# The last graph layer's features: gathered in the merge from a table of their own

## The chip, the cores and the metric

The kernel runs on one core of one Trainium2 chip. Time is device time in microseconds (us) of one launch of the whole program, as the median of several runs. The core's engines are TensorE (PE, with its weight load PEld), VectorE (DVE), ScalarE (ACT), GpSimd (POOL) and SyncE (SP), which work side by side and wait for one another on semaphores; 16 DMA engines move the data. SP and GpSimd issue the transfers spoken of here. A gather with row numbers in a tile (an indirect DMA) is issued by GpSimd.

## The reference

3125 nodes with 256 features and 50,000 edges go through four graph networks, each added to its input and normalized. The change touches only the last one, attention with four heads:

```python
def head(w1, bb1, w2, bb2, a1, aab1, a2, aab2):
    feats = jnp.maximum(x @ w1 + bb1, 0.0) @ w2 + bb2          # [3125, 64]
    x_cat = jnp.concatenate([feats[row], feats[col], elem[:, None]], axis=1)
    hid = jnp.maximum(x_cat @ a1 + aab1, 0.0)                  # [50000, 129]
    e1 = (hid @ a2 + aab2)[:, 0]
    e1 = jax.nn.leaky_relu(e1, negative_slope=0.2)
    w = jnp.exp(e1 - jnp.max(e1))
    pooled = jax.ops.segment_sum(w[:, None] * feats[col], row, num_segments=n)
    row_sum = jax.ops.segment_sum(w, row, num_segments=n) + 1e-10
    return pooled / row_sum[:, None]
h = jax.vmap(head)(W1, b1, W2, b2, A1, ab1, A2, ab2)           # 4 heads
```

The product x_cat @ a1 splits into a part of the row node, a part of the column node and a part of the edge's length, so the kernel works the first two out once per node (129 numbers x 4 heads = 516, called AW) and adds them per edge. The features themselves are 64 x 4 = 256 numbers per node (PF).

## The kernel before

Edges have been sorted by their row node into 416 slots of 128 edges (one edge per partition); all edges of a slot belong to one tile of 125 nodes. The last layer is a sequence of stages, each with a barrier of all engines at its end.

`att_nodes` (from L1680) makes the tables, tile by tile (25 tiles of 125 nodes). PE computes, DVE keeps the row part on the chip (RT, in three bf16 parts), ACT copies the column part (516 numbers, L1788) and the features (256 numbers, L1789) from PSUM into a buffer CB (two in turn), and SP writes it to the table `att_col` in DRAM, 772 numbers a row (L1720). Before ACT refills a CB buffer it waits for the write of two tiles ago (L1786).

`open_list` reads the sorted list: IX (column node of each edge), TI (tile of each slot), LC and so on.

`att_scores` (from L1913) makes four scores per edge, in 52 groups of ROWC = 8 slots. Per slot:
- GpSimd gathers 128 rows of `att_col` by IX into one of eight buffers of C (L1969), after waiting that DVE has used the slot eight back (L1967) and that the features in it have been written out (L1968).
- PE adds up the row part and the length's part by six matmuls (L2045) with a one-hot matrix S (`as_st`) that DVE makes once per group (L1981); four PSUM buffers in turn. At the head of a group PE loads eight tile numbers into registers (L2036).
- DVE adds PSUM and gathered rows (L1990, called add) into one of four buffers Y, then takes the maximum with 0 and multiplies by a2 (L1997, called weighing); both of the weighing's inputs lie in SBUF.
- ACT sums the 129 numbers of each head (L2024, four per slot), and copies eight slots' scores away (L2028).
- SP loads the targets (L1934) and lengths (L1937) two groups ahead, and per pair of slots writes the features, columns AW on of C, to `spill` in DRAM, in slot order (L1947).

`att_weights` turns the scores into weights WA.

`att_merge` (from L2088) sums weighted features by node, in 104 groups of RING = 4 slots, with two sets of buffers. SP loads a group's features from `spill` into F, 512 KB, when DVE and ACT have both finished with the group two back (L2104). ACT copies the group's weights (L2172) and multiplies the features of two heads of the four (L2177, eight instructions); DVE multiplies the other two heads in one instruction (L2133, called product). Both of its inputs lie in SBUF. DVE makes a one-hot matrix (L2126, also two SBUF inputs), PE multiplies it with the products (L2191, one matmul per slot), and DVE adds the result into the node tile's sums (L2147, four per group; the tile numbers are loaded into registers by L2138). The order on DVE is: product of group n, four adds of group n-1, one-hot of group n+1.

`att_out` and `store` divide, add, normalize and write out.

Of the kernel before, what the change touches and what calls it, by code (L numbers as in the profile page):

```python
# [14 lines left out]
F32 = mybir.dt.float32  # L15
# [8 lines left out]
P = 128  # L24
NODES = 3125
# [105 lines left out]
def gnn_kernel(nc, A, out):  # L131
# [13 lines left out]
        "att_col": dram("att_col", [NODES, AW + PF], F32),  # L145
        "spill": dram("spill", [SLOTS * P, PF], F32),
# [1533 lines left out]
def att_nodes(nc, A, T, K, PS, RT):  # L1680
# [9 lines left out]
    with nc.sbuf_tensor("an_w1", [P, PH, 2, D], F32) as W1, nc.sbuf_tensor("an_w2", [P, PH, 2, P], F32) as W2, \  # L1690
# [10 lines left out]
        def _(sp):  # L1701
# [16 lines left out]
            for t in range(TILES):  # L1718
                sp.wait_ge(s_cb, t + 1)
                sp.dma_start(T["att_col"][t * TN:(t + 1) * TN, :], CB[0:TN, t % 2, :]).then_inc(s_out[t % 2], 16)  # L1720
            sp.wait_ge(s_vo, 16 * PARTS)
            for h in range(2):
                sp.wait_ge(s_out[h], 16 * ((TILES + 1 - h) // 2))
# [27 lines left out]
        def _(act):  # L1751
# [21 lines left out]
            for j in range(NST):  # L1773
# [8 lines left out]
                for i in range(ST):  # L1782
                    t = j * ST + i
                    act.wait_ge(s_full[3], 9 * j + 4 + i + 1)
                    if t >= 2:
                        act.wait_ge(s_out[t % 2], 16 * (t // 2))  # L1786
# [114 lines left out]
def att_edges(nc, A, T, K, PS, RT):  # L1901
    with nc.sbuf_tensor("ae_ix", [P, SLOTS], I32) as IX, nc.sbuf_tensor("ae_lc", [P, SLOTS], F32) as LC, \
# [5 lines left out]
        with nc.sbuf_tensor("ae_sums", [P, TILES, PW], F32) as OUT:  # L1908
            att_merge(nc, T, K, PS, LC, TI, WA, OUT)
# [3 lines left out]
def att_scores(nc, A, T, K, PS, RT, IX, TI, WA):  # L1913
# [6 lines left out]
    s_c, s_spill = [n_(f"col{k}") for k in range(ROWC)], [n_(f"spilt{k}") for k in range(ROWC // 2)]  # L1920
    HB3 = 2 * ATT
    spill = T["spill"].rearrange("(g k p) n -> g p k n", k=2, p=P)
    lo = T["lo3"].rearrange("(g c) n -> g (c n)", c=ROWC)
    ew = T["ew3"].rearrange("(g c) k n -> g k c n", c=ROWC)
    with nc.sbuf_tensor("as_c", [P, ROWC, AW + PF], F32) as C, nc.sbuf_tensor("as_y", [P, RING, AW], F32) as Y, \
# [4 lines left out]
        def _(sp):  # L1930
# [12 lines left out]
            def keep(n, h, turn):  # L1943
                for k in range(0, ROWC, 2):
                    sp.wait_ge(s_c[k], 16 * (n + 1))
                    sp.wait_ge(s_c[k + 1], 16 * (n + 1))
                    sp.dma_start(spill[bass.ds(n * (ROWC // 2) + k // 2, 1), :, :, :].rearrange("a p k n -> (a p) k n"),  # L1947
                                 C[:, k:k + 2, AW:]).then_inc(s_spill[k // 2], 16)

            def keep_on(n, h, turn):  # L1950
                sp.wait_ge(s_st, n + 1)
                targets(n + 2, h)
                keep(n, h, turn)
                sp.wait_ge(s_sum, ROWC * (n + 3))
                lengths(n + 2, h)
            in_turn(sp, keep_on, NROW - 2)
            for n in (NROW - 2, NROW - 1):
                keep(n, 0, 0)
            for k in range(ROWC // 2):
                sp.wait_ge(s_spill[k], 16 * NROW)  # L1960
# [127 lines left out]
def att_merge(nc, T, K, PS, LC, TI, WA, OUT):  # L2088
# [9 lines left out]
    spill = T["spill"].rearrange("(g k p) n -> g p k n", p=P, k=RING)  # L2098
# [181 lines left out]
```

## Time and profile before

| | us |
|---|---|
| median of 3 runs (6605.99 to 6614.65) | 6609.76 |
| profiled execution | 6601.2 |
| its span, first to last instruction | 6599.2 |
| score stage, first gather to the end of the window | 5262.9 to 6027 |
| merge, first load to the end of the window | 6043.85 to 6526 |

The profile shows one execution. Its page gives busy time by engine over the whole span: PE 56%, DVE 53%, POOL 35%, ACT 25%. Such shares mix stages with different limits, so what follows is read by stage. Idle time in front of an instruction is put down to whatever released it; "issue" is time in which it waited for nothing that the profile shows. Durations of one instruction are in ns.

### The profile page before, as it was taken

What the parts mean: (1) busy time and instruction counts of PE and PEld (TensorE: products, weight loads), DVE (VectorE), ACT (ScalarE), POOL (GpSimd) and SP (SyncE); (2) the same over time, 40 slices, a digit from 0 to 9 for tenths busy, and PEclk for the clock granted to TensorE, in tenths of its full rate; (3) what the DMA queues carried; (4) which work ended last, traced back from release to release, by engine and by line L of the source; (5) the groups of instructions that cost most, each with busy time, mean ns of one, the idle gap of its engine ahead of it and who ended that gap; (6) DMA issues with size and microseconds to landing.
All of it is one profiled execution on the core that took longest, in us unless ns stands there. A gap on an engine that the chain in (4) does not pass through costs nothing. (4 is left out here: it accounts for less than half of the span.)

```text
span 6599.2 us, 90101 instructions
## 1 busy us (share of the span) xinstructions
PE 3681.0 (56%) x24239; PEld 2648.1 (40%) x24240; DVE 3514.5 (53%) x5907; ACT 1671.8 (25%) x7012; POOL 2321.5 (35%) x2087
## 2 busy tenths in 40 slices
PE   1111111679764111057777787999988766654553
PEld 1111100457542111045655555666656534433432
DVE  3444438443353999967775342222223377776665
ACT  0000001111111111057774000000002376765442
POOL 3777760546520000056661243333210055552000
PEclk9999999989887555578888898999999877777886
DMA  6333320223313111066663333222121299995333
GB/s 215 57 64 57 60 18 1 86 82 113 89 34 139 30 30 25 20 176 192 193 191 64 110 100 107 67 86 77 51 81 37 74 307 316 312 305 190 114 115 115
DMA packets 530151, 741.72 MB, mean 112 GB/s; under 512 B 195389, under 2 KB 425545, under 8 KB 529030
## 3 DMA queue, kind: packets, MB, share of 16 engines
q1 hardware_dynamic: 286550, 400.05, 19.0%
q0 software_dynamic: 156544, 306.91, 17.3%
q10 hardware_dynamic: 86960, 33.59, 1.9%
q8 instruction: 47, 0.77, 0.0%
q14 instruction: 50, 0.41, 0.0%
HBM read 618.64 MB, written 121.48 MB: 112 GB/s over the span
## 5 line engine op out<-in xcount | busy, mean ns | idle before, releaser
L1092 POOL DMA_INDIRECT ge_g<-gat_src,ge_ix x444 | 420.5, 947 | 1222.0 <-PEq L1197 950.0
L373 POOL DMA_INDIRECT counts<-val,idx x392 | 650.0, 1658 | 232.4 <-issue 130.0
L558 PE MATMUL ps<-dc_c,dg_tab 128*128 128x384 f16 x2500 | 693.8, 330 | 49.6 <-DMA dg_tab<-tab 41.5
L559 PE MATMUL ps<-dc_c,dg_tab 128*128 128x256 f16 x2500 | 686.5, 275 | 0.0
L994 DVE CUSTOM_DVE_ANT_0 gm_junk<-gm_ab,gm_mask 128x3200 bf16<-128x3200 f32 x200 | 684.5, 3488 | 0.0
L1969 POOL DMA_INDIRECT as_c<-att_col,ae_ix x416 | 422.3, 1015 | 676.4 <-POOLq L123 347.7
L2045 PE MATMUL ps<-ae_rt,as_st 128*128 x2496 | 456.0, 352 | 304.5 <-DVE as_y L1990 258.4
L1219 PE MATMUL ps<-ge_m,ge_s 128*128 128x260 f32 x1776 | 496.9, 446 | 185.4 <-ACT ge_m L1190 180.3
L2024 ACT ACTIVATE as_j<-as_y 128x129 f32<-128x129 f32 x1664 | 493.7, 298 | 231.2 <-DVE as_y L1997 228.0
L352 PE MATMUL ps<-ones,same 128*128 128x1 bf16 x3136 | 124.6, 165 | 762.9 <-DVEq L323 762.9
L1398 POOL DMA_INDIRECT list<-rec,addr x392 | 387.2, 988 | 422.0 <-POOLq L123 235.2
L1219 PEld LDWEIGHTS ps<-ge_m,ge_s 128*128 128x128 f32 x1776 | 392.6, 225 | 267.9 <-DVE gat_sums L1141 184.7
L2045 PEld LDWEIGHTS ps<-ae_rt,as_st 128*128 128x128 bf16 x2496 | 299.8, 120 | 460.4 <-issue 360.1
L558 PE MATMUL ps<-gin_c,gin_tab 128*128 128x384 f16 x1500 | 421.2, 332 | 63.5 <-DVEq L666 63.5
L622 POOL DMA_INDIRECT list<-rec,addr x392 | 408.7, 1042 | 132.6 <-issue 132.6
L1190 ACT ACTIVATE ge_m<-ge_g,ge_m 128x64 f32<-128x64 f32 x1776 | 431.9, 333 | 9.1
L352 PEld LDWEIGHTS ps<-ones,same 128*128 128x128 bf16 x3136 | 110.3, 104 | 766.5 <-DVEq L323 766.5
L559 PE MATMUL ps<-gin_c,gin_tab 128*128 128x256 f16 x1500 | 413.6, 277 | 0.0
L969 PE MATMUL ps<-ident,gm_c 128*128 128x128 f16 x625 | 70.6, 311 | 602.0 <-DMA gm_c<-counts 602.0
L2191 PE MATMUL ps<-aw_m,aw_s 128*128 128x260 f32 x832 | 269.7, 481 | 234.2 <-DVE aw_m L2133 187.8
L1990 DVE TENSOR_TENSOR as_y<-ps,as_c 128x516 f32<-128x516 f32 x416 | 288.0, 693 | 209.0 <-DMA as_c<-att_col,ae_ix 109.0
L558 PEld LDWEIGHTS ps<-dc_c,dg_tab 128*128 128x128 f16 x2500 | 247.4, 99 | 218.0 <-issue 30.9
(314 smaller groups left out, 6831.1 us busy)
## 6 DMA issues: line engine op xcount, KB each, us to landing
gin_c<-counts SPq DMA_DIRECT2D x75, 800.0 KB
dc_c<-counts SPq DMA_DIRECT2D x75, 800.0 KB, 4.7
spill<-as_c SPq DMA_DIRECT2D x208, 256.0 KB, 5.8
aw_f<-spill SPq DMA_DIRECT2D x104, 512.0 KB
rows<-src_row SPq DMA_DIRECT2D x49, 512.0 KB, 4.2
rows<-dst_row SPq DMA_DIRECT2D x49, 512.0 KB, 5.2
counts<-zeros SPq DMA_DIRECT2D x25, 800.0 KB, 14.9
gm_c<-counts ACTq DMA_DIRECT2D x25, 800.0 KB, 4.8
```

What stands on the lines that cost most here:

```text
L373: pool.indirect_dma_start(out=T["counts"], out_offset=bass.IndirectOffsetOnAxis(ap=IX[:, h, k:k + 1], axis=0), in_=VA[:, h, k:k + 1], in_o ...
L558: pe.matmul(ps[:, 0:HALF], w, C[:, q, s % ST, 0:HALF], start=first, stop=end, skip_group_check=True)
L559: m = pe.matmul(ps[:, 512:512 + REST], w, C[:, q, s % ST, HALF:SW], start=first, stop=end, skip_group_check=True)
L622: pool.indirect_dma_start(out=T["list1"], out_offset=bass.IndirectOffsetOnAxis(ap=K["addr1"][:, c:c + 1], axis=0), in_=K["rec1"][:, c, :], ...
L994: done.append(ch.run(dve.tensor_tensor_reduce(out=J[:, q % 2, :], in0=AB[:, q, :], in1=MK[:, h, :], scale=1.0, scalar=-FAR, op0=ALU.subtra ...
L1092: pool.indirect_dma_start(out=G[:, n % 2, k, :], out_offset=None, in_=T["gat_src"], in_offset=bass.IndirectOffsetOnAxis(ap=IX[:, c:c + 1], ...
L1190: act.activation(o[:, q * HID:(q + 1) * HID], x[:, q * HID:(q + 1) * HID], ACT.Copy, scale=M[:, h, k, 1, GB + q:GB + q + 1]).then_inc(s_ma, 1)
L1219: m = pe.matmul(PS[q][:, 512 * b:512 * b + GB + HB], S[:, h, k, :], M[:, h, k, b, :], start=k % 2 == 0, stop=k % 2 == 1)
L1398: pool.indirect_dma_start(out=T["list3"], out_offset=bass.IndirectOffsetOnAxis(ap=K["addr3"][:, c:c + 1], axis=0), in_=K["rec3"][:, c, :], ...
L1969: pool.indirect_dma_start(out=C[:, k, :], out_offset=None, in_=T["att_col"], in_offset=bass.IndirectOffsetOnAxis(ap=IX[:, c:c + 1], axis=0 ...
L2024: act.activation(J[:, k % 2, q, :], Y[:, k % RING, q * ATT:(q + 1) * ATT], ACT.Copy, accum_out=E[:, h, k * PH + q:k * PH + q + 1]).then_in ...
L2045: m = pe.matmul(o, S[:, h, k, :], RT[:, j, bass.ds(tiles[k], 1), u].rearrange("p a w -> p (a w)"), start=j == 0, stop=j == PARTS - 1)
```

## The change

The table `att_col` is split: `att_col` keeps the 516 numbers for the scores, and a new table `att_ft` holds the 256 features. The gather of the score stage takes rows of `att_col` alone (2064 bytes in place of 3088). The features are no longer written to `spill`; the merge gathers them by the same row numbers IX from `att_ft`, one gather on GpSimd per slot, in place of SP's load per group.

```diff
-        "att_col": dram("att_col", [NODES, AW + PF], F32),
-        "spill": dram("spill", [SLOTS * P, PF], F32),
+        "att_col": dram("att_col", [NODES, AW], F32),
+        "att_ft": dram("att_ft", [NODES, PF], F32),
@@ att_nodes
-                sp.dma_start(T["att_col"][t * TN:(t + 1) * TN, :], CB[0:TN, t % 2, :]).then_inc(s_out[t % 2], 16)
+                sp.dma_start(T["att_col"][t * TN:(t + 1) * TN, :], CB[0:TN, t % 2, 0:AW]).then_inc(s_out[t % 2], 16)
+                sp.dma_start(T["att_ft"][t * TN:(t + 1) * TN, :], CB[0:TN, t % 2, AW:]).then_inc(s_out[t % 2], 16)
...
-                        act.wait_ge(s_out[t % 2], 16 * (t // 2))
+                        act.wait_ge(s_out[t % 2], 32 * (t // 2))
@@ att_scores
-    with nc.sbuf_tensor("as_c", [P, ROWC, AW + PF], F32) as C, ...
+    with nc.sbuf_tensor("as_c", [P, ROWC, AW], F32) as C, ...
-            def keep(n, h, turn):
-                for k in range(0, ROWC, 2):
-                    sp.wait_ge(s_c[k], 16 * (n + 1))
-                    sp.wait_ge(s_c[k + 1], 16 * (n + 1))
-                    sp.dma_start(spill[bass.ds(n * (ROWC // 2) + k // 2, 1), :, :, :].rearrange("a p k n -> (a p) k n"),
-                                 C[:, k:k + 2, AW:]).then_inc(s_spill[k // 2], 16)
-
-            def keep_on(n, h, turn):
+            def rows_on(n, h, turn):
                 sp.wait_ge(s_st, n + 1)
                 targets(n + 2, h)
-                keep(n, h, turn)
                 sp.wait_ge(s_sum, ROWC * (n + 3))
                 lengths(n + 2, h)
...
                 if c >= ROWC:
                     pool.wait_ge(s_used, c + 1)
-                    pool.wait_ge(s_spill[k // 2], 16 * (c // ROWC))
@@ att_merge
-        @block.sync
-        def _(sp):
-            def load(n, h):
-                sp.dma_start(F[:, h, :, :], spill[bass.ds(n, 1), :, :, :].rearrange("a p k n -> (a p) k n")).then_inc(s_f[h], 16)
-            def turn_on(n, h, turn):
-                sp.wait_ge(s_md, n + 1)
...
-                sp.wait_ge(s_ma, RING * (PH - VH) * (n + 1))
...
-                load(n + 2, h)
+        @block.gpsimd
+        def _(pool):
+            for c in range(SLOTS):
+                n, k = c // RING, c % RING
+                if n >= 2:
+                    pool.wait_ge(s_md, n - 1)
+                    pool.wait_ge(s_ma, (PH - VH) * (c - 2 * RING + 1))
+                pool.indirect_dma_start(out=F[:, n % 2, k, :], out_offset=None, in_=T["att_ft"],
+                                        in_offset=bass.IndirectOffsetOnAxis(ap=IX[:, c:c + 1], axis=0)).then_inc(s_f[n % 2], 16)
...
-                dve.wait_ge(s_f[h], 16 * (turn + 1))
+                dve.wait_ge(s_f[h], 16 * RING * (turn + 1))
...
-                act.wait_ge(s_f[h], 16 * (turn + 1))
+                act.wait_ge(s_f[h], 16 * RING * (turn + 1))
```

`s_md` counts DVE's products (one per group), `s_ma` ACT's (two per slot).

## Rows read from the trace of the kernel before

**Rows 1.** Busy time by stretch: us from:to, length, then each engine's busy us
```profile
5262.00:6027.00 765.00, 455.95 (x2496) 299.79 (x2496) 544.35 (x884) 526.93 (x3381) 422.33 (x416) 0.76 0.91 305
6050.00:6526.00 476.00, 269.72 (x832) 184.95 (x832) 303.11 (x626) 230.60 (x930) 0.00 (x0) 0.83 0.38 112
```

**Rows 2.** DMA queues, 5262 to 6027: packets, MB, share of 16 engines
```profile
q0 software_dynamic: 33280, 164.46, 63.0%
q1 hardware_dynamic: 65648, 68.76, 27.9%
```

**Rows 3.** Line L1969, the gather of the scores: ns min/median/max, waits, landing
```profile
L1969 POOL DMA_INDIRECT as_c<-att_col,ae_ix x416: 940/946/1514, 5262.9 to 6013.0; - x139
...
  DMA spill<-as_c: 84.5, 45
...
DMA to landing us min/median/max: 5.3/6.1/7.4
```

**Rows 4.** Groups by line, 5262 to 6027: busy us, mean ns, idle before, releasers
```profile
L2024 ACT ACTIVATE as_j<-as_y 128x129 f32<-128x129 f32 x1664 | 493.7, 298 | 231.2 <-DVE as_y L1997 228.0 <-ACT as_j L2024 1.4 <-issue 0.4
L2045 PE MATMUL ps<-ae_rt,as_st 128*128 x2496 | 456.0, 352 | 304.5 <-DVE as_y L1990 258.4 <-issue 31.9 <-DVE as_st L1981 13.6
L1969 POOL DMA_INDIRECT as_c<-att_col,ae_ix x416 | 422.3, 1015 | 676.4 <-POOLq L123 347.7 <-DVE as_y L1990 158.2 <-issue 86.1
...
L1990 DVE TENSOR_TENSOR as_y<-ps,as_c 128x516 f32<-128x516 f32 x416 | 288.0, 693 | 209.0 <-DMA as_c<-att_col,ae_ix 109.0 <-ACT as_j L2024 60.5 <-PE ps L2045 35.8
```

**Rows 5.** Groups by line, 6048 to 6526
```profile
L2172 ACT ACTIVATE aw_m<-ae_w 128x16 f32 x104 | 22.4, 216 | 227.5 <-DMA aw_f<-spill 223.6 <-PE ps L2191 3.9
```

**Rows 6.** Timeline of the merge: start us, us, what, [idle before <-releaser]
```profile
6043.85 10.41 SPq L2104 DMA_DIRECT2D aw_f<-spill  x4
...
6051.61 0.69 DVE L2133 TENSOR_TENSOR aw_m<-aw_f,aw_m 128x512 f32<-128x512 f32 x1
...
6203.40 0.69 DVE L2133 TENSOR_TENSOR aw_m<-aw_f,aw_m 128x512 f32<-128x512 f32 x1
...
6207.22 0.69 DVE L2126 TENSOR_TENSOR aw_s<-iof,ae_lc 128x512 f32<-128x512 f32 x1
...
6517.29 0.69 DVE L2133 TENSOR_TENSOR aw_m<-aw_f,aw_m 128x512 f32<-128x512 f32 x1
```

**Rows 7.** DMA queue of gathers, 2824 to 3536
```profile
q0 software_dynamic: 35520, 118.24, 59.2%
```

**Rows 8.** DMA queue of SP, 6048 to 6526
```profile
q1 hardware_dynamic: 54055, 53.67, 37.6%
```

**Rows 9.** The page's group of an earlier layer's gather (2080 bytes a row)
```profile
L1092 POOL DMA_INDIRECT ge_g<-gat_src,ge_ix x444 | 420.5, 947 | 1222.0 <-PEq L1197 950.0
```

**Rows 10.** Line L1092, the same gather
```profile
DMA to landing us min/median/max: 3.5/3.8/8.6
```

**Rows 11.** Timelines of DVE and GpSimd in the score stage
```profile
5280.46 1.30 DVE L1997 SCALAR_TENSOR_TENSOR as_y<-as_y,as_a 128x516 f32<-128x516 f32 x2
...
5281.06 1.51 POOL L1969 DMA_INDIRECT as_c<-att_col,ae_ix  x1 [0.30 <-issue]
...
5309.32 0.94 POOL L1969 DMA_INDIRECT as_c<-att_col,ae_ix  x1 [4.99 <-DMA spill<-as_c]
...
5309.42 0.69 DVE L1997 SCALAR_TENSOR_TENSOR as_y<-as_y,as_a 128x516 f32<-128x516 f32 x1
```

**Rows 12.** Who waited for whom, 5040 to 5262: us, times, longest
```profile
ACT an_cb L1788 <- DMA att_col<-an_cb: 46.4, 15, 4.6
```

**Rows 13.** DMA, 5050 to 5250: busy tenths in 40 slices, and SP's queue
```profile
DMA  1333100002332000003331000023320000033324
...
q1 hardware_dynamic: 3387, 10.49, 16.2%
```

**Rows 14.** Line L2036, PE's register loads in the score stage
```profile
L2036 PEldq FUSED_REGOPS  x442: 46/146/157, 5263.3 to 6002.6; - x148
...
L2036 PEldq TENSOR_LOAD <-ae_ti x52: 587/618/1142, 5262.7 to 5999.6; - x52
```

More of the change, by code:

```diff
@@ L1908, in att_edges @@
         with nc.sbuf_tensor("ae_sums", [P, TILES, PW], F32) as OUT:
-            att_merge(nc, T, K, PS, LC, TI, WA, OUT)
+            att_merge(nc, T, K, PS, IX, LC, TI, WA, OUT)
             att_out(nc, T, K, OUT)
@@ L1919, in att_scores @@
     s_lo, s_ew = [n_(f"lo{h}") for h in range(2)], [n_(f"ew{h}") for h in range(2)]
-    s_c, s_spill = [n_(f"col{k}") for k in range(ROWC)], [n_(f"spilt{k}") for k in range(ROWC // 2)]
+    s_c = [n_(f"col{k}") for k in range(ROWC)]
     HB3 = 2 * ATT
-    spill = T["spill"].rearrange("(g k p) n -> g p k n", k=2, p=P)
     lo = T["lo3"].rearrange("(g c) n -> g (c n)", c=ROWC)
     ew = T["ew3"].rearrange("(g c) k n -> g k c n", c=ROWC)
-    with nc.sbuf_tensor("as_c", [P, ROWC, AW + PF], F32) as C, nc.sbuf_tensor("as_y", [P, RING, AW], F32) as Y, \
+    with nc.sbuf_tensor("as_c", [P, ROWC, AW], F32) as C, nc.sbuf_tensor("as_y", [P, RING, AW], F32) as Y, \
             nc.sbuf_tensor("as_j", [P, 2, PH, ATT], F32) as J, nc.sbuf_tensor("as_lo", [P, 2, ROWC * P], BF16) as LO, \
@@ L1941, in _ @@
                 lengths(h, h)
-            def keep(n, h, turn):
-                for k in range(0, ROWC, 2):
-                    sp.wait_ge(s_c[k], 16 * (n + 1))
-                    sp.wait_ge(s_c[k + 1], 16 * (n + 1))
-                    sp.dma_start(spill[bass.ds(n * (ROWC // 2) + k // 2, 1), :, :, :].rearrange("a p k n -> (a p) k n"),
-                                 C[:, k:k + 2, AW:]).then_inc(s_spill[k // 2], 16)
-            def keep_on(n, h, turn):
+            def rows_on(n, h, turn):
                 sp.wait_ge(s_st, n + 1)
                 targets(n + 2, h)
-                keep(n, h, turn)
                 sp.wait_ge(s_sum, ROWC * (n + 3))
                 lengths(n + 2, h)
[L1956 to L1960, printed above, removed]
+            in_turn(sp, rows_on, NROW - 2)
+            for h in range(2):
+                sp.wait_ge(s_lo[h], 16 * (NROW // 2))
+                sp.wait_ge(s_ew[h], 16 * (NROW // 2))
         @block.gpsimd
@@ L2085, in att_weights, with att_merge @@
     sem.clear()
-def att_merge(nc, T, K, PS, LC, TI, WA, OUT):
+def att_merge(nc, T, K, PS, IX, LC, TI, WA, OUT):
     sem = Semaphores(nc)
@@ L2097, in att_merge @@
     VW = VH * PO
-    spill = T["spill"].rearrange("(g k p) n -> g p k n", p=P, k=RING)
     with nc.sbuf_tensor("aw_f", [P, 2, RING, PF], F32) as F, nc.sbuf_tensor("aw_m", [P, 2, RING, PW], F32) as M, \
             nc.sbuf_tensor("aw_s", [P, 2, RING, P], F32) as S, nc.Block() as block:
-        @block.sync
-        def _(sp):
-            def load(n, h):
-                sp.dma_start(F[:, h, :, :], spill[bass.ds(n, 1), :, :, :].rearrange("a p k n -> (a p) k n")).then_inc(s_f[h], 16)
-            def turn_on(n, h, turn):
-                sp.wait_ge(s_md, n + 1)
-                sp.sem_inc(s_taken3, 1)
-                sp.wait_ge(s_ma, RING * (PH - VH) * (n + 1))
-                sp.sem_inc(s_taken3, 1)
-                load(n + 2, h)
-            for h in range(2):
-                load(h, h)
-            in_turn(sp, turn_on, SG - 2)
-            for h in range(2):
-                sp.wait_ge(s_f[h], 16 * (SG // 2))
+        @block.gpsimd
[7 more added lines that the diff above has]
+                                        in_offset=bass.IndirectOffsetOnAxis(ap=IX[:, c:c + 1], axis=0)).then_inc(s_f[n % 2], 16)
         @block.vector
```

2 lines of the change are left out of this document (1 added, 1 removed).

## The prediction

> **What bounds the kernel now.** The windows by stage come first, because the change touches three stretches that run one after another. In the score stage (5262 to 6027 us) the DMA engines are 0.91 busy at 305 GB/s, and no compute engine is: per slot of 128 edges (416 slots) DVE has 544.35 / 416 = 1.31 us, ACT 1.27 and PE 1.10, where a slot takes 765 / 416 = 1.84 [rows 1]. The queue view says whose bytes these are: the gathers hold 63.0% of the 16 DMA engines, SP's queue 27.9% [rows 2]. The gather's own rows show what this does: a gather lands 6.1 us after its issue, and GpSimd sat 84.5 us waiting for a spill write, since a slot's buffer is free only when its features have been written out [rows 3]. The grouped lines say who pays: DVE's add waits 109.0 us for gathered rows, ACT waits 228.0 us for DVE, PE 258.4 us for DVE [rows 4]. So the end of this stage is set by memory traffic and the buffers it holds, and the reader should see that three compute engines and GpSimd would all fit into about 1.3 us per slot.
>
> In the merge (6050 to 6526 us) DMA is at 0.38 and DVE, the busiest engine, at 303 of 476 us [rows 1]. ACT waits 223.6 us for the loads of features, the largest wait there [rows 5], but that is not what sets the pace: DVE's product for a group of four slots starts at 6203.40, its next one-hot at 6207.22 with the next product right behind, and in between DVE loads registers and adds four times. The first and the last of 104 products start at 6051.61 and 6517.29: 465.7 / 103 = 4.52 us per group [rows 6]. The merge is DVE's own chain of issue and adds, with GpSimd wholly idle.
>
> **The change, part by part.**
>
> Score stage, removed: 208 spill writes (52 groups of 8 slots, one write per pair) and a third of the gather's bytes (3088 to 2064 per row). Their waits go too, both GpSimd's for the write and SP's for the gather. What is left for the DMA engines: a gather of 2080-byte rows stands in the trace of an earlier layer (2824 to 3536 us). Its queue took 59.2% of 712 us x 16 engines for 444 x 128 rows, 118.7 ns a row [rows 7], so 53248 rows x 0.1187 / 16 = 395 us. SP's queue keeps 52 loads of targets and of lengths: its 27.9% x 765 = 213 us, less 53248 spill rows at the 53 ns that a 1024-byte row takes in the merge (37.6% x 478 x 16 / 54055) [rows 8], 176 us, leaves 37. Together 432 us: DMA is no longer last. A gather then lands as that one does, 3.8 us after issue [rows 10]. Eight slots of buffer are 10 us of work, so landing is hidden.
>
> What is late next is GpSimd, which issues one gather per slot. One takes 0.946 us, then 0.30 us pass (the bracket in the timeline), 1.25 in all [rows 3, 11]. But 415 intervals at 1.25 hold only when nothing stretches one. The gather that started at 5281.06, 0.6 us into two of DVE's weighing instructions (as_y times as_a, both in SBUF; they ended at 5281.76), took 1.51, ending 0.8 us after DVE let go; one that started 0.1 us before such an instruction took 0.94, and DVE's instruction kept its 0.69 [rows 11]. The mean of 1.015 says what that cost in the stage, 0.069 per gather, with DVE busy in 544 of 765 us [rows 1, 4]. In a stage of about 570 us DVE is busy 1.34 times as densely, so 0.093: 1.25 + 0.093 = 1.34. From above: a weighing instruction covers 0.69 of every 1.25 us, 0.55 of the starts, and a start at a random point of it waits for what is left less 0.13 us (as at 5281.06: 0.70 left, 0.57 waited), 0.227 us in the mean: 1.25 + 0.125 = 1.375. I take 1.355. From below, DVE's 1.31 per slot holds anyway. The stage: 415 x 1.355 = 562, plus what follows the last gather's start, 14.0 us now (6013.0 to 6027) less 2.3 for the earlier landing, 12: 574 against 764. **Minus 190.** Ends: 1.31 throughout gives 556 (minus 208); the far end is PE's, under the rivals (minus 116).
>
> SP in that stage loses four issues per group and its waits on the gathers; its loads of targets and lengths now go out earlier. I cost this at nothing: each has a group of 10 us to land, and no wait on lengths shows among DVE's and PE's rows [rows 4].
>
> Here the Trainium skill ("SBUF — State Buffer", Who interferes with whom) has a rule: a DVE instruction with two SBUF inputs contends with a GpSimd instruction that reads SBUF, and whichever starts first blocks the other. The gather of 5281.06 agrees for the one direction [rows 11]. By the rule as written the gather would hold DVE as well, which the 0.69 us instruction at 5309.42, inside a gather, denies; its time is the last rival below.
>
> Merge, moved: 104 loads by SP of 512 KB, off any path, become 416 gathers on GpSimd of 128 rows of 1024 bytes. No trace row shows such a gather. Issue: I take 0.946 + 0.30, since the gathers of 3088 bytes have a median of 0.946 and those of 2080 a mean of 0.947 [rows 3, 9]. Four are 5.0 us per group, more than DVE's 4.52: **GpSimd becomes last.** On top come DVE's one-hot and product, 0.69 us and two SBUF inputs each, back to back today from 6207.22 on [rows 6]. The stages lock: with the last gather of a group issued at time 0, it lands 2.85 later (3.8 - 0.95), ACT's copy of the weights takes 0.3, so DVE's product covers 3.3 to 4.0 and, after about 0.9 of register loads and four adds at 0.65, its one-hot starts near 7.6. The gathers start at 0.3, 1.55, 2.8, 4.05, and 5.3, 6.55, 7.8: one start falls in the one-hot, 0.3 to 0.4 us. I take 5.3 per group; ends 5.0 and, with both instructions hit for 0.56, 6.1. The sum: 104 x 5.3 = 551, plus landing past the last issue 2.55, ACT 0.45, and from the last product to the stage's end 8.7 as now (6517.29 to 6526): 563, against 482 now (6043.85 to 6526) [rows 1, 6]. **Plus 81** (plus 50 to plus 164).
>
> The new waits: GpSimd waits before a gather for DVE's product of two groups back and for ACT's products of the same slot. Behind it on GpSimd are only the next gathers; for these wait ACT's copy of the weights, then DVE. The product of group n ends 2.85 + 0.3 + 0.8 = about 4.0 us after its last gather's issue, and the first gather of n+2 is due after the 5.0 to 5.3 us in which n+1 is issued: 1 us in hand. DMA load is 53248 rows at 53 to 119 ns, 176 to 396 us of some 550.
>
> Feature table, added: per node tile one write of 125 rows of 3088 bytes becomes two, of 2064 and 1024. ACT waited 15 of 25 times, 46.4 us, for the write to free its buffer [rows 12]. The DMA share in its slices is never above 0.3 while these writes run, which is what 5 of 16 engines give, so 25 rows go through each; a row takes 16.2% x 200 us x 16 / 3387 = 153 ns [rows 13]. Bytes stay; priced as 119 + 53 ns, the two come to 19 ns more per row, 0.47 us per write. 15 x 0.5 = **plus 8** (0, if price goes by bytes alone, to 15, if SP's second issue adds as much again). The ten other tiles hide it behind PE and ACT.
>
> **Sum:** -190 + 81 + 8 = -101. The profiled execution's time was 6601.2 (span 6599.2 plus 2.0); that gives 6500. The median of the three runs lies 8.6 above it, so the forecast is 6509.
>
> **Rivals.**
> *No stretching, 1.25 in both.* For: the earlier layer's 444 gathers have a mean of 0.947, so there next to none is stretched [rows 9]. Then the scores stand at DVE's 1.31 (-208), the merge at 5.0 (+50), nodes +5: -153, 6457.
> *PE keeps the score stage.* Granted clock there is 0.76 of full, thus about half the time at the lower level of 1.2 GHz [rows 1]. At that level six matmuls of 258 columns are 1.29 us; eight slots, with PE's register loads at the head of a group (0.62 + 8 x 0.146 = 1.8 us [rows 14]), come to 12.1: 52 x 12.1 + 19 for filling and emptying = 648, -116. Then -116 + 81 + 8 = -27: 6583. Against: PE waited for DVE 258.4 us, and was 456 of 765 us busy [rows 1, 4].
> *Slower: the refill loop of the merge.* Two buffers of four slots: the first gather of n+2 waits for the product of n. If the last gather lands L after issue, the loop of two groups is (L - 0.95) + 1.2 + 5.0, and it decides from L = 4.75 on. L was 5.3 to 7.4 in the score stage, under 0.91 DMA load [rows 1, 3], and up to 8.6 in the earlier layer [rows 10]. At 7.4 a group takes 6.3, with 0.3 of stretching 6.6: +216; -190 + 216 + 8 = +34, 6644. At 8.6, about 6705. It outweighs the scores' gain from about L = 6.7. Against: the DMA load is about half here, and 3.8 was the median with the gather's queue at 59.2% [rows 7, 10].
> *GpSimd holds DVE.* A gather in progress would keep a one-hot or a product waiting to its end: a one-hot and a product each wait up to 0.95: 4.52 + 1.9 = 6.4 per group, +196, thus +14: 6624. The row of 5309.42 speaks against it [rows 11]. (This is the Trainium skill's rule of "SBUF — State Buffer" in its other direction.)
>
> **How the numbers follow.** Forecast 0.54 (6470 to 6555 by itself), no stretching 0.20, PE 0.13, refill loop 0.09, DVE held 0.04. The range 6440 to 6605 takes in the first three and leaves out about 0.13. A change below 0.2% (13 us) can't be told from none here. Faster 0.86 (the first three, less a tail), same 0.05 (PE case at its worst, DVE held at its mildest), slower 0.09.
>
> **What would show it.** Score stage near 574 us with DMA near 0.75, the gather landing in 4 us, GpSimd's idle time before a gather put to issue, its mean above 1.015; ACT's and PE's waits for DVE shrunk. Merge near 562 us; DVE waiting at the product for ACT's weights and ACT for gathers; GpSimd without waits for DVE or ACT between gathers. Wrong if a gather of 1024 bytes takes other than 0.95 us, if GpSimd waits in the merge for DVE, or if PE's row in the scores has next to no idle time.

## The result and the profile after

The changed kernel takes 6464.8 us (median of 4 runs, 6460.15 to 6468.63) against 6612.2 (4 runs) of the kernel before: ratio 0.9777, 95% interval 0.9760 to 0.9794. The forecast was 6509 and the range 6440 to 6605. Profiled execution against profiled execution it is 6468.6 against 6601.2, 132.6 us less.

Where the time went, read from the starts of each stage's first and last instruction:

| stretch | before | after | difference | forecast |
|---|---|---|---|---|
| up to the first score gather | 5262.9 | 5262.3 | -0.6 | +8 |
| first score gather to first load or gather of the merge | 780.95 | 567.0 | -214 | -190 |
| from there to the last add | 481.2 | 562.5 | +81.3 | +81 |
| the rest | | | +0.7 | 0 |

The windows of the two stages after (from:to, length, busy us and count of PE, PE's weight load, DVE, ACT and POOL, then PE's clock, DMA share and GB/s); they answer to [rows 1]:

```profile
5262.00:5811.00 549.00, 380.86 (x2496) 281.02 (x2496) 529.73 (x884) 514.29 (x3381) 406.45 (x416) 0.82 0.76 226
5829.00:6393.00 564.00, 308.91 (x832) 212.39 (x832) 319.83 (x625) 232.31 (x936) 414.18 (x416) 0.76 0.34 97
```

In the score stage nearly the same busy time of DVE and ACT (529.73 and 514.29 us) now fills 549 us, not 765: DVE is 0.96 busy. DMA fell from 0.91 to 0.76. The merge has become longer than DVE's 320 us of work by a wide margin, and POOL, idle there before, is busy for 414.

The score stage's queues (packets, MB, share of the 16 engines) and its groups by line, which answer to [rows 2] and [rows 4]:

```profile
q0 software_dynamic: 33280, 109.93, 67.5%
q1 hardware_dynamic: 9036, 14.22, 8.8%
```
```profile
L2014 ACT ACTIVATE as_j<-as_y 128x129 f32<-128x129 f32 x1664 | 492.4, 298 | 28.5 <-DVE as_y L1987 26.7 <-issue 0.7 <-ACT as_j L2014 0.2
L1959 POOL DMA_INDIRECT as_c<-att_col,ae_ix x416 | 406.5, 977 | 474.0 <-POOLq L123 344.8 <-issue 110.0 <-DVE as_y L1980 19.2
L2035 PE MATMUL ps<-ae_rt,as_st 128*128 x2496 | 380.9, 323 | 165.2 <-DVE as_y L1980 103.6 <-issue 47.9 <-DVE as_st L1971 13.6
L1980 DVE TENSOR_TENSOR as_y<-ps,as_c 128x516 f32<-128x516 f32 x416 | 284.2, 688 | 9.6 <-ACT as_j L2014 4.8 <-PE ps L2035 3.3 <-DMA as_c<-att_col,ae_ix 0.7
```

DVE's wait for gathered rows went from 109.0 to 0.7 us and ACT's for DVE from 228.0 to 26.7. GpSimd's gather has a mean of 977 ns (1015 before). Its idle time between gathers is 129.2 us (110.0 under issue, 19.2 put to DVE), and 415 x 0.30 = 124.5 of that is the pause that follows every gather. So it waits for a free slot for only some 5 us: GpSimd's own chain fills this stage as fully as DVE's work does.

The merge by line and the last lines of its gather's own view; the wait of ACT answers to [rows 5]:

```profile
L2097 POOL DMA_INDIRECT aw_f<-att_ft,ae_ix x416 | 414.2, 996 | 139.8 <-issue 85.6 <-ACT aw_m L2159 44.7 <-SPq L2089 6.8
L2108 DVE TENSOR_TENSOR aw_s<-iof,ae_lc 128x512 f32<-128x512 f32 x104 | 74.6, 717 | 0.2 <-DVE ae_sums L2103 0.2
L2115 DVE TENSOR_TENSOR aw_m<-aw_f,aw_m 128x512 f32<-128x512 f32 x104 | 72.0, 692 | 35.4 <-ACT aw_m L2154 32.0
L2154 ACT ACTIVATE aw_m<-ae_w 128x16 f32 x104 | 22.4, 216 | 312.5 <-DMA aw_f<-att_ft,ae_ix 164.6 <-issue 147.9
```
```profile
L2097 POOL DMA_INDIRECT aw_f<-att_ft,ae_ix x416: 942/946/1467, 5829.3 to 6375.5; - x139
```

The gather of 1024 bytes a row has the same median, 946 ns, as that of 3088 bytes [rows 3]. 415 intervals in 546.2 us are 1.316 each, 5.27 us per group. GpSimd's idle time before them (85.6 + 44.7, and 2.7 put to DVE) is 133 us, of which 415 x 0.30 = 125 is the pause that follows every gather: it waits for almost nothing, and DVE and ACT wait for it. The timeline shows the shape of one group (start us, us, what, [idle before <-releaser]):

```profile
6101.50 0.95 POOL L2097 DMA_INDIRECT aw_f<-att_ft,ae_ix  x1 [0.30 <-issue]
...
6102.56 0.69 DVE L2108 TENSOR_TENSOR aw_s<-iof,ae_lc 128x512 f32<-128x512 f32 x1
6102.75 1.31 POOL L2097 DMA_INDIRECT aw_f<-att_ft,ae_ix  x1 [0.30 <-issue]
6103.53 0.69 DVE L2115 TENSOR_TENSOR aw_m<-aw_f,aw_m 128x512 f32<-128x512 f32 x1 [0.28 <-ACT aw_m L2154]
...
6107.81 0.69 DVE L2108 TENSOR_TENSOR aw_s<-iof,ae_lc 128x512 f32<-128x512 f32 x1
6108.11 1.21 POOL L2097 DMA_INDIRECT aw_f<-att_ft,ae_ix  x1 [0.30 <-issue]
```

DVE's one-hots start 5.25 us apart. The gather of 6102.75 started 0.19 us into one of them and took 1.31 instead of 0.95; so did the one of 6108.11, 0.30 into the next, with 1.21. DVE's own instructions, inside which these started, kept their 0.69. It goes the other way when the two start together:

```profile
5856.62 0.76 DVE L2108 TENSOR_TENSOR aw_s<-iof,ae_lc 128x512 f32<-128x512 f32 x1
5856.66 0.94 POOL L2097 DMA_INDIRECT aw_f<-att_ft,ae_ix  x1 [0.30 <-issue]
```

This gather started 0.04 us into the one-hot, was not stretched, and the one-hot took 0.76. Of the 94 gathers that start inside a one-hot in this trace, 59 start in its first 0.04 us and keep their 0.95, while the one-hot takes 0.72 to 0.76. Those that start later are stretched (at 0.04 itself it goes either way), to 1.44 at 0.05 us, 1.31 at 0.19 and 1.02 at 0.49. A few hundredths of a microsecond thus decide whether a gather costs half a microsecond more.

### The profile page after: what moved, and what is told of

It is laid out like the page before. It is cut to its first block and busy times, and to the rows that moved or that the text cites. A ratio compares the mean times of both kernels' runs of the same rounds, so it can differ in the third digit from the quotient of the medians.

```text
span 6466.6 us, 88906 instructions
## 1 busy us (share of the span) xinstructions
PE 3643.2 (56%) x24239; PEld 2656.4 (41%) x24240; DVE 3510.5 (54%) x5907; ACT 1660.1 (26%) x7012; POOL 2721.6 (42%) x2503
## 5 line engine op out<-in xcount | busy, mean ns | idle before, releaser
L1092 POOL DMA_INDIRECT ge_g<-gat_src,ge_ix x444 | 420.6, 947 | 1219.3 <-PEq L1197 947.3
L1959 POOL DMA_INDIRECT as_c<-att_col,ae_ix x416 | 406.5, 977 | 474.0 <-POOLq L123 344.8
L2014 ACT ACTIVATE as_j<-as_y 128x129 f32<-128x129 f32 x1664 | 492.4, 298 | 28.5 <-DVE as_y L1987 26.7
L2035 PE MATMUL ps<-ae_rt,as_st 128*128 x2496 | 380.9, 323 | 165.2 <-DVE as_y L1980 103.6
L2097 POOL DMA_INDIRECT aw_f<-att_ft,ae_ix x416 | 414.2, 996 | 139.8 <-issue 85.6
L2173 PE MATMUL ps<-aw_m,aw_s 128*128 128x260 f32 x832 | 308.9, 536 | 277.5 <-ACT aw_m L2159 277.5
L2035 PEld LDWEIGHTS ps<-ae_rt,as_st 128*128 128x128 bf16 x2496 | 281.0, 113 | 265.0 <-issue 179.9
L2173 PEld LDWEIGHTS ps<-aw_m,aw_s 128*128 128x128 f32 x832 | 212.4, 268 | 373.5 <-ACT aw_m L2159 331.0
```

The costliest lines, as they stand in the source:

```text
L1092: pool.indirect_dma_start(out=G[:, n % 2, k, :], out_offset=None, in_=T["gat_src"], in_offset=bass.IndirectOffsetOnAxis(ap=IX[:, c:c + 1], ...
L2014: act.activation(J[:, k % 2, q, :], Y[:, k % RING, q * ATT:(q + 1) * ATT], ACT.Copy, accum_out=E[:, h, k * PH + q:k * PH + q + 1]).then_in ...
L2035: m = pe.matmul(o, S[:, h, k, :], RT[:, j, bass.ds(tiles[k], 1), u].rearrange("p a w -> p (a w)"), start=j == 0, stop=j == PARTS - 1)
L2097: pool.indirect_dma_start(out=F[:, n % 2, k, :], out_offset=None, in_=T["att_ft"], in_offset=bass.IndirectOffsetOnAxis(ap=IX[:, c:c + 1], ...
L2173: pe.matmul(PS[k][:, 512 * h:512 * h + PW], S[:, h, k, :], M[:, h, k, :], start=True, stop=True).then_inc(s_mg, 1)
```

## Experiments

Each kernel is the changed one with the edit shown. Experiments 1 to 6 are one run each, experiments 7 to 9 five. Beside each stands the kernel before on the same chip: one run in experiments 1 to 4, the median of nine from 5 on. "After" is the changed kernel. It was profiled a second time beside experiment 8, and is called after-again there; the two traces show how far one kernel's own executions differ.

**1 and 2. What the two removals in the score stage are worth apart.** Experiment 1 lets the scores gather rows of 3088 bytes again (features at the end), without the writes; the merge still gathers from the table of its own.

```
-        "att_col": dram("att_col", [NODES, AW], F32),
+        "att_col": dram("att_col", [NODES, AW + PF], F32),
...
-    with nc.sbuf_tensor("as_c", [P, ROWC, AW], F32) as C, ...
+    with nc.sbuf_tensor("as_c", [P, ROWC, AW + PF], F32) as C, ...
```

> The changed kernel, but the score stage gathers rows of 772 numbers again (3088 bytes); the spill writes stay away and the merge still gathers from its own table (its features are written twice to DRAM). Theory A (the stage was held by the DMA engines' sum, and either half of it taken away is enough to let DVE set the pace): the gathers alone ask 53248 rows x 145 ns / 16 = 482 us, with SP's loads 519, under DVE's 535; DMA share near 0.93, score stage (first gather to the window's end) 550 to 580 us, against 549 with narrow rows. Rival B (the width of the gather was what mattered): stage above 650. Merge unchanged at 564 in both.

Experiment 2 keeps the narrow gather and writes 1024 bytes per edge out as before (the first columns of the slot, which nobody reads).

```
+            def keep(n, h, turn):
+                for k in range(0, ROWC, 2):
+                    sp.wait_ge(s_c[k], 16 * (n + 1))
+                    sp.wait_ge(s_c[k + 1], 16 * (n + 1))
+                    sp.dma_start(spill[...], C[:, k:k + 2, 0:PF]).then_inc(s_spill[k // 2], 16)
...
+                    pool.wait_ge(s_spill[k // 2], 16 * (c // ROWC))
```

> The changed kernel with the spill writes back in the score stage (the first 256 of the 516 gathered numbers, same sizes, same waits of SP and GpSimd; nothing reads them). Theory A by the sum: 395 + 176 + 37 = 608 us of DMA, more than DVE's 535, so DMA is last again at a share of 0.9 or more: stage 620 to 680. Rival B (width of the gather): stage stays below 570. Together with the run of the wide gather this splits the 214 us of the stage.

Measured: 6494.4 (before 6607.5) and 6580.8. First the score window of experiment 1 and its landing, then the same of experiment 2:

```profile
5281.00:5831.00 550.00, 378.74 (x2496) 280.48 (x2496) 529.62 (x884) 514.37 (x3381) 407.32 (x416) 0.82 0.93 325
...
DMA to landing us min/median/max: 4.4/5.5/7.6
```
```profile
5261.00:5924.00 663.00, 410.50 (x2496) 288.56 (x2496) 540.61 (x886) 525.95 (x3381) 424.82 (x416) 0.79 0.90 270
...
DMA to landing us min/median/max: 3.9/4.6/7.0
```

The wide gather alone puts the DMA share at 0.93 and the landing at 5.5 us, and the stage is as short as in after (550 against 549 us): its gathers run from 5281.7 to 5817.2, 535.5 us against 534.6. The writes alone cost 114 us at a share of 0.90. So the bytes of the gather are worth nothing once the writes are gone, and a DMA share of 0.9 is harmless by itself. Both kernels move the same bytes, 178.8 MB. The queues of experiment 1, then of experiment 2, tell them apart:

```profile
q0 software_dynamic: 33280, 164.46, 82.7%
q1 hardware_dynamic: 9036, 14.22, 10.0%
```
```profile
q0 software_dynamic: 33280, 109.93, 58.5%
q1 hardware_dynamic: 65756, 68.76, 31.0%
```

With the wide gather the two queues hold 92.7% of 550 us, 510 us of the 16 DMA engines, which fits beside DVE's 530. With the writes they hold 89.5% of 663 us, 593 us, more than DVE has. In the kernel before it was 90.9% of 765, 695 us [rows 2]. The expectation's sum of DMA work (519 and 608 us) said just this. So two causes are not told apart here. One is the DMA engines' work, which alone accounts for at least 593 - 549 = 44 of the 114 us, an estimate. The other is that the writes hold slots: GpSimd waited 42.4 us for them, and DVE 36.5 for rows. (More slots in place of fewer writes would separate the two; that wasn't tried.)

```profile
POOL as_c L1971 <- DMA spill<-as_c: 42.4, 46, 3.5
```

From the gathers' span (750.1 before) the writes' removal is 214.6 alone and the width's 103.3 alone, and both together 215.5. Either removal helps, the first alone suffices: beyond it GpSimd's chain, DVE and ACT set the floor (experiment 6). The 26 us by which experiment 1 is slower than after stand elsewhere: its first score gather starts 19.4 us later, since a third more bytes are written per node, and its merge's gathers took 5.5 longer.

**3. Is all of the +81 GpSimd's?** SP loads 512 KB per group as before, from the feature table in order; the gathers by edge are left out, so the features merged are not the edges' own.

```
-        @block.gpsimd
...
+        @block.sync
+            def load(n, h):
+                sp.dma_start(F[:, h, :, :], T["att_ft"][0:RING * P, :].rearrange("(k p) n -> p k n", p=P)).then_inc(s_f[h], 16)
```

> The changed kernel, but the merge's features come by SP, 512 KB per group as in the kernel before, always the same 512 rows of the feature table (so the features are not those of the edges); no gather in the merge. Theory: the whole of the merge's 81 us is GpSimd's issue, so the merge goes back to 482 us and the kernel to about 6383. Rival (the merge is longer for another reason than who loads, such as PE's clock of 0.76 against 0.83): it stays above 520.

Measured: 6387.4 (before 6607.5), 77 below after, and 81.2 below after's profiled execution. The products run from 5837.9 to 6303.3, 465.4 us, as in [rows 6]:

```profile
L2122 DVE TENSOR_TENSOR aw_m<-aw_f,aw_m x104: 683/684/686, 5837.9 to 6303.3; 128x512 f32<-128x512 f32 x104
```

The merge goes back to 4.52 us a group, DVE's own chain, and DVE's one-hot back to 684 ns. All of the +81 comes with GpSimd's gathers.

**4. Without the one-hots.** DVE's one-hot for each group is left out (the old one is merged again), so only the product can stretch a gather.

```
-                    same(n + 1, 1 - h)
+                    dve.sem_inc(s_s, 1)
```

> The changed kernel, with the merge's one-hot matrix made for the first two groups only (the result uses these for all). DVE's cycle per group loses 0.6 us, and one of the two DVE instructions with two SBUF inputs per group is gone. Theory (GpSimd's issue sets the merge, stretched by DVE's two such instructions): a group goes from 5.27 us to between 5.0 and 5.15, minus 12 to 28 us in all, and the gather's mean from 996 to below 975 ns. Rival (the pace comes from the loop through DVE and ACT, the refill of the buffers): the 0.6 us count in full, minus 50 us or more. Second rival (no stretching by the one-hot): no change, within 5 us.

Measured: 6464.95 (before 6607.5), no gain. The gathers took 540.1 us and had a mean of 980 ns. In after they took 546.2 us, but in after-again, the same kernel with its one-hots, 542.0:

```profile
L2097 POOL DMA_INDIRECT aw_f<-att_ft,ae_ix x416 | 409.4, 984 | 140.4 <-issue 92.9 <-ACT aw_m L2159 40.0 <-SPq L2089 6.8
```

Taking 71 us of DVE's work away thus moved the merge by 2 to 6 us, hardly more than two executions of one kernel differ, so DVE isn't last. The theory's 12 to 28 us did not come, nor the mean below 975 ns; its second rival (no change, within 5 us) came nearest. The stretching was 14.1 us (416 x the mean, less 0.946), against 20.7 in after and 15.9 in after-again. The timelines show why the one-hot's share is small: the second gather of a group starts inside the one-hot about 92 times in 104, but 59 of these starts in after and 83 in after-again lie in its first 0.04 us and cost nothing. Together these second gathers lost 11.6 us in after and 2.9 in after-again. The third, which starts inside the product, lost 9 to 13 us in all three. The theory had read the hit as a chance, and it is a phase to which the engines lock.

**5. Four feature buffers in place of two.** This takes GpSimd's waits for the product of two groups back away.

```
-    with nc.sbuf_tensor("aw_f", [P, 2, RING, PF], F32) as F, ...
+    with nc.sbuf_tensor("aw_f", [P, NB, RING, PF], F32) as F, ...        (NB = 4)
```

> The changed kernel with four sets of feature buffers in the merge in place of two, so that GpSimd may run four groups ahead. Theory (GpSimd's issue, 415 x 1.246 = 517 us, plus 21 of stretching and some 8 of waits, makes the merge's 546): at most the waits go, minus 0 to 10 us. Rival (the refill loop through landing, ACT and DVE sets the pace): the merge drops to DVE's 4.52 per group or to 5.0, minus 28 us or more.

Measured: 6476.9 (before 6618.9, on another chip). The gathers took 550.4 us, no less than with two, and stretched more: mean 1022 ns.

```profile
L2098 POOL DMA_INDIRECT aw_f<-att_ft,ae_ix x416 | 425.2, 1022 | 133.3 <-issue 74.9 <-ACT aw_m L2164 46.9 <-SPq L2090 6.9
```

The loop of buffers is no bound. The stretching (31.7 us) rose because the lock was lost: the second gather still starts inside the one-hot 89 times, but only 9 starts fall into its first 0.04 us, and these gathers lost 26.0 us.

**6. Is DVE alone last in the score stage?** The weighing (as_y times as_a) is done on 258 of its 516 columns, so half the scores are unweighted.

```
-    ... out=Y[:, k % RING, :], in0=Y[:, k % RING, :], scalar=0.0, in1=A2[:, :],
+    ... out=Y[:, k % RING, 0:2 * ATT], in0=Y[:, k % RING, 0:2 * ATT], scalar=0.0, in1=A2[:, 0:2 * ATT],
```

> The changed kernel, with DVE's weighing in the score stage done for 258 of the 516 numbers only (two heads' scores are left unweighed). DVE then needs about 0.95 us per slot in place of 1.21. Theory C (DVE, ACT at 8 x 1.205 + 0.65 = 10.3 us per group, and GpSimd at 8 x 1.25 = 10.0 are tied in the stage): the stage stays within 10 us of 549. Rival D (DVE alone sets it, the others have room): the stage goes down by 50 us or more.

Measured: 6469.0 (before 6618.9). The stretch from 5250 to 5800, and DVE's add in it:

```profile
5250.00:5800.00 550.00, 377.66 (x2489) 280.53 (x2490) 437.00 (x882) 501.47 (x3321) 406.64 (x416) 0.82 0.77 226
...
L1980 DVE TENSOR_TENSOR as_y<-ps,as_c 128x516 f32<-128x516 f32 x411 | 285.1, 694 | 92.2 <-ACT as_j L2014 59.5 <-PE ps L2035 26.0 <-issue 0.5
```

DVE's busy time fell by about 92 us, the waits of its add rose from 9.6 to 92.2, and the gathers still took 533.2 us. GpSimd's idle time between them was 127.5 us (86.8 under issue, 40.7 put to DVE), of which 124.5 is the pause: it waited 3 us, so its own chain makes the 533. In after that chain, its stretching included, is 406.5 + 124.5 = 531 us, DVE's work 530 and ACT's 514: three engines lie within 3% of each other, and DVE is not last alone.

**7, 8 and 9. Can the merge's gathers start earlier?** If GpSimd's chain sets the end, slots gathered ahead of the merge should pay 1.3 us each. The first try (experiment 7) has six buffers and issues 10 gathers behind the last score gather, 8 ahead of the reduction over partitions that the weights need, and 4 behind it:

```
+            for c in range(10):
+                gather(pool, c)
...
+            for c in range(10, 18):
+                gather(pool, c)
             pool.wait_ge(s_part, 1)
             pool.partition_all_reduce(MA[:, :], MX[:, :], P, MAX_OF_ALL).then_inc(s_max, 1)
+            for c in range(18, 22):
+                gather(pool, c)
```

> The changed kernel with six sets of feature buffers, and the first 22 of the merge's 416 gathers issued earlier: 10 behind the last gather of the score stage, 8 before and 4 behind GpSimd's reduction in the stage between. GpSimd is idle there for 32 us. Theory (every gather in the merge costs GpSimd's 1.3 us and nothing else is last): minus 22 x 1.31 = 29 us, with the buffers' effect minus 29 to 38: about 6431. Rival (DVE's cycle is as close behind as its wait for ACT's weights, 32 us, says, and takes over): minus 10 to 20.

Measured: 6473.35 (5 runs, 6468.81 to 6477.25), ratio 0.9780 [0.9766, 0.9793]: no gain. GpSimd's timeline shows who took it back:

```profile
5814.88 0.94 POOL L1913 DMA_INDIRECT aw_f<-att_ft,ae_ix  x1 [0.30 <-issue]
5826.06 0.94 POOL L1913 DMA_INDIRECT aw_f<-att_ft,ae_ix  x1 [10.24 <-SPq L2056]
...
5837.29 0.95 POOL L1913 DMA_INDIRECT aw_f<-att_ft,ae_ix  x1 [0.30 <-issue]
5844.11 0.39 POOL L2081 PARTITION_ALL_REDUCE am_a<-am_m  x1 [5.87 <-issue]
5844.69 2.80 POOL L1913 DMA_INDIRECT aw_f<-att_ft,ae_ix  x1 [0.19 <-issue]
```

The block of the weights opened 10.24 us after the tail's last gather, and the reduction, whose input was ready at 5836.8, started at 5844.11, 5.87 us behind the last gather ahead of it (5822.05 in after). The gather that met DVE's 1.89 us instructions took 2.80. The first product came at 5862.4 against 5836.8, 25.6 us later.

The second try (experiment 8) makes one block of weights and merge, has four buffers, 4 gathers in the tail and the others behind the reduction without a barrier, and clears the sums first:

```
+            pool.wait_ge(s_part, 1)
+            pool.partition_all_reduce(MA[:, :], MX[:, :], P, MAX_OF_ALL).then_inc(s_max, 1)
+            for c in range(RING, SLOTS):
...
             ch(dve.memset(OUT[:, :, :], 0.0))
             dve.sem_inc(s_acc, 2 * RING)
+            dve.wait_ge(s_w0, 16)
```

> The weights' block and the merge become one block, with four feature buffers; GpSimd gathers the first group of features (4) right behind the last score gather and goes on with the second group as soon as the reduction over the partitions is done, without a barrier between; DVE clears the sums while it waits for the small load that it used to wait for idle. Theory (the end is set by GpSimd's chain of gathers, and the early gathers of the run before were paid back because the block's ends waited for them, about 10 us behind the last one, and because the reduction stood behind 8 of them): the reduction stays near 5822, gathers run without a gap from there, 412 of them at 1.31 us end near 6364 (after: 6375.5), total 6452 to 6457, against 6464.8 of after. Rival (the refill and DVE's loop set the pace, so that an earlier start is only a longer wait later): gathers end where they did, near 6375, with waits for DVE or ACT on GpSimd above 10 us in sum, total 6462 to 6467. Rival (the 4 gathers in the tail hold the barrier as the 10 did): the reduction slips to 5828 or later, total 6460 to 6470.

> The changed kernel itself, unedited, on the same chip and against the same runs of the kernel before, so that the joined kernel can be set against it in one study: 6462 to 6472, ratio 0.977 to 0.979. Both theories say the same here.

Measured on one chip: 6465.8 (5 runs) joined, 6463.75 (5 runs, 6461.64 to 6468.51) for the changed kernel again; both have ratio 0.9777. The reduction slipped to 5828.30, for two reasons. The block opened 2.3 us later behind the last score gathers (SP's small load went out 550.5 us after the first score gather, 548.2 in after), as the rival on the tail's gathers had it, and the clearing (5.47 us) now stood ahead of the reduction. So the second group's first gather came at 5828.88, 4 slots ahead of after, and the last at 6372.07. The third try (experiment 9) moves the clearing behind the subtraction:

> The joined kernel with one line moved: DVE clears the sums after its last subtraction instead of ahead of the first addition. In the joined kernel the clearing (5.47 us) began at 5813.65, when the small load had already landed, so it hid behind nothing and pushed the reduction from 5822.05 to 5828.30; here it falls into the time in which ScalarE takes the exponential and GpSimd refills. Theory (the start of GpSimd's chain sets the end one for one): reduction at 5822 to 5824, second group's first gather at 5823 to 5825, last gather 5 to 6 us earlier than the joined kernel's 6372.1, so near 6366, total 6458 to 6462. Rival (the stretching of gathers by DVE's long instructions takes it back, or the merge's pace varies by more than this from run to run): last gather at 6370 or later, total 6463 to 6467.

Measured: 6472.9 (5 runs; before 6621.3 on that chip), ratio 0.9776 [0.9763, 0.9789]. Here everything from the first score gather on (5269.56) was 7.3 us late, so it is read from that start: the reduction came at +563.1 (after +559.8, joined +566.6; the block still opened 3.4 us later than in after), the gather of the fifth slot at +563.7 (after +572.2), the last gather at +1110.1 (after +1113.2, and +1109.0 in after-again). 8.5 us ahead of after at the start became 3.1 at the end, and after-again was ahead of both. GpSimd's gathers by line of this kernel:

```profile
L1913 POOL DMA_INDIRECT aw_f<-att_ft,ae_ix x416 | 426.7, 1026 | 126.6 <-issue 71.4 <-ACT aw_m L2153 45.1 <-DVE aw_m L2105 10.1
```

The mean rose from 996 ns (984 in after-again) to 1026, 12 us over 416, of which 6 came back as shorter waits (126.6 us of idle time against 133.0). It rose with every variant that has more buffers (1022 with four alone, 1028 with six, 1016 joined). So the rival holds in both halves: the stretching took most of what the earlier start gained, and what is left is no more than the 4.2 us by which the merge's gathers differ between after and after-again (546.2 and 542.0). No version beat the changed kernel. From the first score gather to the last gather of the merge they took 1110.1 to 1117.9 us (experiments 5 and 7 to 9), the changed kernel 1109.0 and 1113.2 in its two profiled executions.

## Why the prediction came out as it did

*What bounds the score stage: right in sum, half right in cause.* That memory traffic and the buffers it holds set it, and that the compute engines would fit into 1.3 us a slot, was right. It blamed the gather's bytes and the writes alike; experiments 1 and 2 show that taking the writes away is enough. Which of the two, traffic or held buffers, carries how much stays open (experiment 2).

*Score pace 1.355 us per slot: mis-sized, measured 1.288* (534.6 / 415). This is the larger miss: -214 against -190. Of the working, 0.946 + 0.30 held, and the stretching of 0.093 did not: it was 0.031 (977 less 946). It had been scaled from the stretching before by DVE's density, as if a gather's start were a random point of DVE's work. Before, that nearly held: by the timelines some 142 of 416 gathers started inside a weighing and lost 0.20 us each, where the prediction's working gives 0.227. After, some 160 did, 0.38 of the starts in place of its 0.55, and they lost 0.08 each. So its sign "mean above 1.015" came out as 0.977. DVE's timeline in the middle of the stage:

```profile
5551.64 0.68 DVE L1980 TENSOR_TENSOR as_y<-ps,as_c 128x516 f32<-128x516 f32 x1
5552.24 0.68 DVE L1987 SCALAR_TENSOR_TENSOR as_y<-as_y,as_a 128x516 f32<-128x516 f32 x1
5552.85 0.68 DVE L1980 TENSOR_TENSOR as_y<-ps,as_c 128x516 f32<-128x516 f32 x1
```

A slot of DVE's work is 1.21 us (5551.64 to 5552.85), a gather with its pause 1.25: the two move past each other by 0.04 a slot. A gather once stretched falls behind the instruction that hit it and stays clear for the slots that follow: of the 36 gathers that took over 1.0 us, most stand 8 or 16 slots behind the one before, in step with DVE's groups of eight. That the step between groups is what brings them together again is a reading that no experiment isolates. The lower end of the prediction, DVE's 1.31, was too high as well: DVE's work in the stage came out at 529.73 us and not the 544.35 of [rows 1], 1.27 a slot. (The add's mean fell from 693 to 688 ns; the rest isn't explained by the means of its instructions.) The tail was put at 12 us; it took the 14.1 from 5796.9 to 5811. The landing of 3.8 us from which the 12 came is what the same gather has in experiment 6 (median), so the tail did not shorten with the landing.

*"DMA is no longer last", 432 us: right.* 0.76 of 549 us is 417. *SP's loads at nothing: right*. DVE waits for the first load of targets, 11.9 us (12.6 before), and DVE and PE for no other.

*The merge, +81: right in its mechanism, in part by luck in its size.* The gather of 1024 bytes at 0.946 + 0.30 and GpSimd last held, and experiment 3 gives the whole 81 back. The 5.3 us per group against 5.27 is made up otherwise than forecast: the stretching is 20.7 / 104 = 0.20 us a group and not 0.3 to 0.4, and waits of 8 us in all add 0.08. Nor does it come from one hit on the one-hot alone: the third gather of a group starts inside the product (73 times, 8.9 us). The phases had been worked out with a landing of 3.8 us; experiment 7's gathers of features landed in 2.8 (median). The granted clock of PE fell from 0.83 to 0.76 there, which costs nothing as PE waits 277.5 us for ACT's products.

*Feature table, +8: wrong, measured -2.6 from the nodes' first load of the stage (5018.0 before, 5020.0 after) to the first score gather.* ACT waited 45.2 us for writes against 46.4, and SP's queue tells why [rows 13]:

```profile
ACT an_cb L1789 <- DMA att_ft<-an_cb: 45.2, 15, 3.9
```
```profile
q1 hardware_dynamic: 6644, 10.50, 16.0%
```

Twice the packets for the same bytes take the same share, 16.0% against 16.2%: here the price goes by bytes. The prediction had priced two rows of 2064 and 1024 bytes by rows of other stages and directions (reads by GpSimd's queue, SP's loads) and added them. Its own lower end, 0 if bytes alone decide, was the answer. (The DMA share in [rows 13] also reaches 0.4 in its last slice, where the prediction read never above 0.3; its 153 ns a row doesn't rest on that.) Experiment 1 shows the other side: a third more bytes written raises ACT's wait to 60.3 us and delays the first score gather by 19.

*The rivals.* No stretching: not so, but nearer in the score stage (1.288) than the forecast; its price there was again DVE's 1.31. The measured time lies 8 us above its total, 6457, and 44 below the forecast's 6509, just under the 6470 to 6555 that the prediction gave the forecast by itself. That nearness is partly chance: the rival's merge (+50) was 31 us too low. PE in the score stage: fallen, PE waits 103.6 us for DVE. The refill loop: fallen by experiment 5; its condition was a landing above 4.75 us in the merge, and GpSimd waited 8 us in all. GpSimd holds DVE: in the merge the one-hot has a mean of 717 ns and the product of 692, where both have 684 without gathers (experiment 3), so a gather does hold DVE, but by 0.03 us in the mean and 0.08 at most in a one-hot, and not by 0.95. This also sets the bounds of the rule in the Trainium skill's "SBUF — State Buffer", Who interferes with whom, that the issue order decides who blocks: a gather that starts behind a DVE instruction waits for it nearly to its end, as the rule says, but a gather that starts first or together with it holds DVE hardly at all, which the rule doesn't say.

The profiled sum was -132.6 and not -101: -24 from the scores, -9 from the nodes, +1 from the rest. The other 12 of the 44 us between 6509 and 6464.8 lie between profile and median: 8.6 had been added for it, and this profiled execution stood 3.8 above its median.

## To carry to other kernels

Before pricing a resource that is 0.9 busy, add up its own work and set it beside that of the other engines, and ask which buffers its traffic holds. The same 179 MB cost nothing here as wide gathers (510 us of DMA work, share 0.93) and 114 us as narrow gathers and writes (593 us, share 0.90). A busy share alone tells neither. When three engines lie within 3% of one another, relieving one gains nothing, as halving one's largest instruction showed. An indirect gather has a price per instruction on GpSimd that its row length does not change, so moving 416 of them into a stage of its own costs 416 x 1.25 us, whatever the bytes. Starting some of them earlier paid nothing in three tries: first what stood behind them, a block's end and a reduction, came later, and then the stretching and the spread between executions took what was left. Before calling a few microseconds an effect, profile the same kernel twice.

## What the runs showed of the hardware

- An indirect gather of 128 rows takes 0.946 to 0.949 us of GpSimd (medians) and 0.30 us after it with rows of 1024, 2064 and 3088 bytes alike, and with DMA shares from 0.34 to 0.93.
- A gather that starts while DVE runs an instruction with two SBUF inputs waits nearly to its end: 0.36 us and 0.26 us for starts 0.19 and 0.30 us into one of 0.69, and 1.85 us for one that started 0.16 us into an instruction of 1.89 with another right behind (experiment 7). In the other direction DVE's 684 ns became 692 and 717 in the mean.
- The order of the two starts decides within a few hundredths of a microsecond: a gather that starts in the first 0.04 us of a one-hot keeps its 0.95 us and the one-hot takes 0.72 to 0.76; one that starts 0.05 us into it takes 1.44 and the one-hot its 0.69.
- The stretching does not follow DVE's density: 31 ns a gather in the score stage, where DVE is 0.96 busy, and 50 in the merge, where it is 0.57 (38 in after-again); with four or six buffers 70 to 82. It follows where in DVE's instruction the gather starts.
- In experiment 7, 10.2 us passed between the tail's last gather and GpSimd's first instruction of the next block, and 5.9 between a row of gathers and the reduction, though that kernel's feature gathers landed 2.8 us after issue (median). What fills the time stays open.
- When SP's queue wrote each row of 3088 bytes as two, of 2064 and 1024, the same bytes took the same share of the DMA engines (6644 packets in 16.0%, 3387 in 16.2%).
